# Another order of the engines' calls in a two-layer graph kernel

### Which function is being tuned?

```python
# layer 0
Xw = X @ Wv + bv
sj = Xw @ aw[:d, 0]
si = Xw @ aw[d:, 0]
e = leaky_relu(sj[:, None, :] + si[:, :, None] + ab[0], negative_slope=0.2)
alpha_matrix = A * exp(e)
transition = alpha_matrix / (sum(alpha_matrix, axis=-1, keepdims=True) + 1e-12)
for k in range(3):
    H = H + Xk @ Wk[k] + bk[k]
    Xk = einsum('bij,bjd->bid', transition, Xk)
h = relu(H)
# layer 1
weight = adj * exp(einsum('bqd,bkd->bqk', query, keyt))
weight = weight / sum(weight, axis=2, keepdims=True)
o = einsum('bqk,bkd->bqd', weight, value)
# the whole
x = layernorm(x + layer0(x, adj))
x = layernorm(x + layer1(x, adj))
```

### What was edited?

The four call lists are replaced. No call is added, dropped or changed, and no call moves to another engine; the loads and stores are issued as before. On ScalarE high_t(0) goes ahead of high_x(2), and high_w(3) ahead of high_w2(1). On VectorE score_columns comes first, and calls for the two graphs of a pair stand more often side by side. On TensorE u_x(0) and u_x(1) go ahead of z_(2) and z_(3), and vs(3), vs(4) ahead of o(2). The core of the diff, with the rest of each list left out:

```diff
@@ @block.gpsimd @@
-            low_w2(0); low_first_x(1); low_x(1); low_w(0); low_t(0); low_x(3); low_t(1); low_v_weights(1)
-            rstd1_(0); x1_bv_(0); alpha_(2); rstd1_(1); x1_bv_(1); low_wt(0); w(1); low_wt(1); low_t(3)
-            rstd2_(0); rstd1_(2); x1_bv_(2); rstd2_(1); rstd1_(3); low_wt(2); w(3); low_wt(3); w(4); low_wt(4)
-            w(5); rstd2_(2); low_wt(5); rstd2_(3); x1_bv_(3); w(6); w(7); low_wt(7); rstd2_(4); rstd2_(5)
-            rstd2_(6); rstd2_(7)
+            low_w2(0); low_first_x(1); low_x(1); low_w(0); low_t(0); low_t(1); rstd1_(0); low_x(3)
+            x1_bv_(0); low_v_weights(1); alpha_(2); rstd1_(1); x1_bv_(1); w(1); low_t(3); low_wt(0)
+            low_wt(1); rstd1_(2); x1_bv_(2); rstd2_(0); rstd2_(1); rstd1_(3); w(3); low_wt(2); low_wt(3)
+            w(4); low_wt(4); w(5); x1_bv_(3); low_wt(5); rstd2_(2); rstd2_(3); w(6); w(7); low_wt(7)
+            rstd2_(4); rstd2_(5); rstd2_(6); rstd2_(7)
@@ @block.scalar @@
-            high_w2(0); high_w2(1); high_first_x(0); high_first_x(1); high_w(3); high_w(1); high_x(1)
-            high_qk(0); high_z(0); high_qk(1); e(0); high_z(1); high_w(0); high_z(2); high_z(3); e(1)
-            high_x(2); high_t(0); high_x(3); high_u(0); high_m(); high_u(1); high_v_weights(0); high_t(1)
-            high_v_weights(1); high_u(2); high_z(4); high_z(5); high_u(3); e(2); high_x1t(0); high_z(6)
-            high_g(0); x1_(3); high_t(2); high_z(7); e(3); e_score_(0); high_u(4); high_v(0); high_wt(0)
-            high_u(5); high_x1t(1); e_score_(1); high_wt(1); high_t(3); high_v(1); y_out_(0); high_u(6)
...
+            high_w2(0); high_w(3); high_w2(1); high_first_x(0); high_first_x(1); high_w(1); high_z(0)
+            high_x(1); high_z(1); high_qk(0); e(0); high_qk(1); high_w(0); high_z(2); e(1); high_z(3)
+            high_t(0); high_u(0); high_u(1); high_m(); high_x(2); high_x(3); high_t(1); high_u(2); high_u(3)
+            high_v_weights(0); high_v_weights(1); high_x1t(0); e(2); high_z(4); high_z(5); high_g(0)
+            high_z(6); high_t(2); e_score_(0); e(3); high_u(4); high_u(5); high_wt(0); x1_(3); high_v(0)
+            e_score_(1); high_x1t(1); high_v(1); high_t(3); high_z(7); high_wt(1); high_g(1); x1_(5)
...
@@ @block.vector @@
-            low_w2(1); score_columns(); low_first_x(0); low_w(3); score_constants(); low_w(1); s_columns(0)
-            s_columns(1); low_qk(0); low_z(0); low_qk(1); s_columns(2); e_max_(0); s_columns(3); alpha_(0)
-            low_z(1); low_z(2); row_sum_eps_(0); row_inv_(0); low_z(3); e_max_(1); t_all_(0); alpha_(1)
-            split_biases(); low_x(2); row_sum_eps_(1); row_inv_(1); low_u(0); attention_columns(); low_u(1)
-            t_all_(1); low_m(); y1_(0); low_v_weights(0); stats1_(0); y1_(1); mean1(0); stats1_(1)
-            s_columns(4); mean1(1); var1(0); low_u(2); s_columns(5); low_z(4); x1_(0); x1_(1); low_z(5)
-            low_u(3); e_max_(2); y1_(2); low_x1t(0); stats1_(2); y1_(3); mean1(2); s_columns(6); stats1_(3)
-            row_sum_eps_(2); mean1(3); var1(1); row_inv_(2); low_z(6); shift1(3); x1_(2); t_all_(2)
...
+            score_columns(); low_w(3); low_first_x(0); low_w2(1); score_constants(); s_columns(0); low_w(1)
+            low_z(0); s_columns(1); low_z(1); low_qk(0); e_max_(0); alpha_(0); low_qk(1); s_columns(2)
+            s_columns(3); row_sum_eps_(0); row_inv_(0); t_all_(0); split_biases(); low_z(2); e_max_(1)
+            alpha_(1); low_u(0); low_u(1); attention_columns(); row_sum_eps_(1); row_inv_(1); low_x(2)
+            low_z(3); t_all_(1); y1_(0); y1_(1); stats1_(0); stats1_(1); mean1(0); mean1(1); var1(0)
+            low_m(); low_u(2); low_u(3); s_columns(4); x1_(0); x1_(1); s_columns(5); low_x1t(0); y1_(2)
+            e_max_(2); stats1_(2); y1_(3); stats1_(3); low_v_weights(0); row_sum_eps_(2); row_inv_(2)
+            mean1(2); low_g(0); s_columns(6); s_columns(7); low_z(4); mean1(3); var1(1); t_all_(2); low_t(2)
...
+            low_v(5); low_v(6); mean2(3); var2(2); low_last_g(0); low_last_g(1); var2(3); shift2(2); den_(4)
+            low_v(7); den_(5); den_inv_(4); den_inv_(5); o_scale_(4); shift2(3); o_scale_(5); y2_(4); y2_(5)
+            stats2_(4); stats2_(5); den_(6); low_wt(6); mean2(4); den_(7); den_inv_(6); den_inv_(7); var2(4)
+            mean2(5); o_scale_(6); o_scale_(7); var2(5); y2_(6); y2_(7); shift2(4); stats2_(6); stats2_(7)
+            mean2(6); var2(6); mean2(7); y_out_(5); var2(7); y_out_(6); y_out_(7)
@@ @block.tensor @@
-            score_weights(); score_bias(); z_(0); z_(1); spread_s(0); z_(2); z_(3); u_x(0); spread_s(1)
-            row_sum_(0); u_x(1); spread_inv(0); m_products(); u(0); row_sum_(1); u(1); u_x(2); spread_inv(1)
-            h_x(0); h(0); h_x(1); h(1); u(2); z_(4); z_(5); u_x(3); u(3); spread_s(2); h_x(2)
-            x1_transposes(0); h(2); h_x(3); h(3); z_(6); row_sum_(2); g_(0); spread_inv(2); z_(7); u_x(4)
-            spread_s(3); u_x(5); vs(0); u(4); u(5); x1_transposes(1); row_sum_(3); vs(1); o(0); spread_inv(3)
-            h_x(4); h(4); h_x(5); h(5); u_x(6); u(6); g_(1); o(1); u_x(7); u(7); h_x(6); h(6)
-            x1_transposes(2); h_x(7); h(7); vs(2); g_(2); vs(3); o(2); x1_transposes(3); vs(4); o(3); vs(5)
-            values(6); last_g(0); last_g(1); values(7); o(4); o(5); scores(6); scores(7); den_mm(6); den_mm(7)
-            o(6); o(7)
+            score_weights(); score_bias(); z_(0); z_(1); u_x(0); spread_s(0); u_x(1); z_(2); z_(3)
+            row_sum_(0); spread_s(1); spread_inv(0); m_products(); u(0); u(1); u_x(2); row_sum_(1); h_x(0)
+            h(0); spread_inv(1); h_x(1); h(1); u_x(3); u(2); u(3); z_(4); z_(5); h_x(2); spread_s(2)
+            x1_transposes(0); h_x(3); h(2); h(3); g_(0); row_sum_(2); z_(6); z_(7); spread_inv(2); vs(0)
+            spread_s(3); u_x(4); u(4); u_x(5); u(5); vs(1); row_sum_(3); x1_transposes(1); spread_inv(3)
+            h_x(4); h(4); h_x(5); h(5); o(0); o(1); g_(1); u_x(6); u(6); u_x(7); u(7); x1_transposes(2)
+            h_x(6); h_x(7); h(6); h(7); g_(2); vs(2); vs(3); vs(4); x1_transposes(3); o(2); o(3); vs(5)
+            values(6); last_g(0); last_g(1); values(7); o(4); o(5); scores(6); scores(7); den_mm(6)
+            den_mm(7); o(6); o(7)
```

More of the change, by code:

```diff
@@ L526, in y_out_ @@
                                      scale=rstd2[:, r, i:i + 1]).then_inc(y_out_set[g], 1)
-            high_w2(0); high_w2(1); high_first_x(0); high_first_x(1); high_w(3); high_w(1); high_x(1)
-            high_qk(0); high_z(0); high_qk(1); e(0); high_z(1); high_w(0); high_z(2); high_z(3); e(1)
-            high_x(2); high_t(0); high_x(3); high_u(0); high_m(); high_u(1); high_v_weights(0); high_t(1)
-            high_v_weights(1); high_u(2); high_z(4); high_z(5); high_u(3); e(2); high_x1t(0); high_z(6)
-            high_g(0); x1_(3); high_t(2); high_z(7); e(3); e_score_(0); high_u(4); high_v(0); high_wt(0)
-            high_u(5); high_x1t(1); e_score_(1); high_wt(1); high_t(3); high_v(1); y_out_(0); high_u(6)
[L535 to L538, removed]
+            high_w2(0); high_w(3); high_w2(1); high_first_x(0); high_first_x(1); high_w(1); high_z(0)
[4 more added lines that the diff above has]
+            e_score_(1); high_x1t(1); high_v(1); high_t(3); high_z(7); high_wt(1); high_g(1); x1_(5)
+            high_u(6); high_u(7); high_x1t(2); high_g(2); y_out_(0); e_score_(2); high_v(2); e_score_(3)
+            high_wt(2); high_v(3); high_wt(3); high_v(4); e_score_(4); high_x1t(3); high_wt(4); e_score_(5)
+            e_c_(6); high_v(5); high_v(6); high_last_g(0); high_wt(5); high_last_g(1); high_v(7); e_c_(7)
+            y_out_(2); e_score_(6); e_score_(7); high_wt(6); high_wt(7); y_out_(3); y_out_(4)
         @block.vector
@@ L846, in _ @@
-            t_all_(1); low_m(); y1_(0); low_v_weights(0); stats1_(0); y1_(1); mean1(0); stats1_(1)
-            s_columns(4); mean1(1); var1(0); low_u(2); s_columns(5); low_z(4); x1_(0); x1_(1); low_z(5)
-            low_u(3); e_max_(2); y1_(2); low_x1t(0); stats1_(2); y1_(3); mean1(2); s_columns(6); stats1_(3)
-            row_sum_eps_(2); mean1(3); var1(1); row_inv_(2); low_z(6); shift1(3); x1_(2); t_all_(2)
-            s_columns(7); low_g(0); low_t(2); low_z(7); e_max_(3); alpha_(3); w(0); low_u(4); low_v(0)
@@ L851, in _ @@
[L851 to L860, removed]
@@ L861, in _ @@
-            var2(5); o_scale_(7); stats2_(6); y2_(7); shift2(4); mean2(6); stats2_(7); var2(6); mean2(7)
-            var2(7); y_out_(5); y_out_(6); y_out_(7)
+            score_columns(); low_w(3); low_first_x(0); low_w2(1); score_constants(); s_columns(0); low_w(1)
+            low_z(0); s_columns(1); low_z(1); low_qk(0); e_max_(0); alpha_(0); low_qk(1); s_columns(2)
+            s_columns(3); row_sum_eps_(0); row_inv_(0); t_all_(0); split_biases(); low_z(2); e_max_(1)
+            alpha_(1); low_u(0); low_u(1); attention_columns(); row_sum_eps_(1); row_inv_(1); low_x(2)
@@ new lines, in _ @@
```

(15 more changed lines are left out.)

### What did one profiled run look like?

The page is one execution under the profiler, slowest core; times in us unless marked ns, Lnnn a source line. Parts: engine busy times, 40 slices in busy tenths (PEclk is TensorE's granted clock), DMA queues, the critical chain, the costliest instruction groups (busy, mean ns, idle before and its releaser), DMA issues.

```text
span 72.4 us, 1381 instructions; the slowest of 8 cores (69.5 to 72.4 us)
## 1 busy us (share of the span) xinstructions
PE 59.8 (83%) x426; PEld 55.9 (77%) x426; DVE 53.5 (74%) x197; ACT 36.0 (50%) x102; POOL 29.5 (41%) x51
## 2 busy tenths in 40 slices
PE   4986098999519999999999999999999999788100
PEld 1275096999519999999999999999999899676000
DVE  1002946884955739969788889989998999999970
ACT  5105538990257612490296934454357678852300
POOL 4003415070057090374317226330863458927350
PEclk9999965999999569999999999999999999999655
DMA  0968998999600000000000000020002000040044
GB/s 0 209 152 243 252 293 271 329 275 301 235 25 0 0 0 5 0 0 0 0 9 5 0 0 0 0 72 0 9 0 72 0 0 5 0 145 5 0 145 144
DMA packets 4651, 5.79 MB, mean 80 GB/s; under 512 B 609, under 2 KB 3108, under 8 KB 4644
## 3 DMA queue, kind: packets, MB, share of 16 engines
q1 hardware_dynamic: 4644, 5.71, 27.1%
HBM read 4.66 MB, written 1.05 MB: 79 GB/s over the span
## 4 chain that ended last, share of the span: by engine, by line
PE 46%; DVE 16%; SPq 13%; DMA 12%; issue 4%; ACT 2%; POOL 2%; POOLq 1%; DVEq 0%
PE layer L872 28%; DMA xt_in<-in_xt 12%; PE xg_bank L872 6%; PE vo_banks L872 6%; DVE y L806 4%; SPq L266 2%; DVE v_lo L767 2%; SPq L240 2%; DVE stats L813 2%; PE xg_bank L1012 2%; PE layer L991 2%; SPq L246 2%; POOL t_lo L332 1%; SPq L249 1%; DVE o_scale L796 1%
## 5 line engine op out<-in xcount | busy, mean ns | idle before, releaser
L872 PE MATMUL layer<-w_hi,xt_hi 128*128 128x256 f32 (+1 forms) x48 | 15.6, 325 | 2.4 <-DVE w_lo L592 2.4
L872 PE MATMUL layer<-w_hi,xt_lo 128*128 128x256 f32 (+1 forms) x48 | 14.4, 301 | 0.0
L872 PE MATMUL layer<-w_lo,xt_hi 128*128 128x256 f32 (+1 forms) x48 | 14.4, 300 | 0.0
L872 PEld LDWEIGHTS layer<-w_hi,xt_hi 128*128 128x128 f32 x48 | 10.1, 211 | 2.6 <-issue 2.5
L872 PEld LDWEIGHTS layer<-w_hi,xt_lo 128*128 128x128 f32 x48 | 10.0, 208 | 0.0
L872 PEld LDWEIGHTS layer<-w_lo,xt_hi 128*128 128x128 f32 x48 | 9.9, 207 | 0.0
L350 POOL TENSOR_TENSOR x_bv<-x,bv_all 128x256 f32<-128x256 f32 x8 | 5.9, 760 | 5.7 <-DVE y L806 3.1
L370 POOL TENSOR_TENSOR rstd<-var_eps,minus_half 128x1 f32<-128x1 f32 x8 | 4.5, 571 | 2.0 <-DVE var_eps L823 2.0
L332 POOL TENSOR_TENSOR t_lo<-t_all,t_hi 128x256 fp32r<-128x256 f32 x3 | 2.5, 823 | 6.7 <-ACT t_hi L447 6.7
L339 POOL TENSOR_TENSOR rstd<-var_eps,minus_half 128x2 f32<-128x2 f32 x4 | 2.8, 706 | 5.7 <-DVE var_eps L721 5.7
L573 DVE TENSOR_TENSOR w_lo<-wk_raw,w_hi 128x256 fp32r<-128x256 f32 x1 | 0.8, 819 | 5.7 <-ACT w_hi L387 5.7
(11 more groups left out here) (190 smaller groups left out, 209.8 us busy)
## 6 DMA issues: line engine op xcount, KB each, us to landing
wk_raw<-in_Wk SPq DMA_DIRECT2D x4, 256.0 KB, 5.7
x_in<-in_x SPq DMA_DIRECT2D x4, 256.0 KB, 8.1
out<-y_out SPq DMA_DIRECT2D x8, 128.0 KB, 1.7
xt_in<-in_xt SPq DMA_DIRECT2D x3, 256.0 KB, 7.8
adjt_in<-in_adjt SPq DMA_DIRECT2D x4, 128.0 KB, 7.5
wv0t_raw<-in_Wv0t SPq DMA_DIRECT2D x1, 256.0 KB, 3.0
xt_in<-in_xt SPq DMA_DIRECT2D x2, 128.0 KB, 4.6
wq_raw<-in_Wq SPq DMA_DIRECT2D x1, 256.0 KB, 6.3
```

Source lines behind the costliest of these rows:

```text
L872: last = mm(to, s, m, start=start and n == 0, stop=stop and n == len(terms) - 1, skip_group_check=True)
```

### What were the times without the change?

| | us |
|---|---|
| time before, median of 2 runs (75.62 to 75.95) | 75.79 |
| the profiled execution's own time | 74.2 |
| its span on the slowest core | 72.4 |
| spans of the 8 cores | 69.5 to 72.4 |
| busy: TensorE / VectorE / ScalarE / GpSimd | 59.8 / 53.5 / 36.0 / 29.5 |

### What was predicted before the run?

TensorE waiting for other engines' chains to about 30 us, then TensorE busy to 54.6 us, then VectorE bound the kernel; -2.33 - 0.8 - 0.4 + 1.0 = -2.5 us gave 73.3 us, range 71.2 to 75.1.

### What happened to the run time?

Run time went down by 4.5%.

The kernel after took 72.35 us (median of 11 runs, 71.54 to 72.69) beside 75.62 us for the kernel before (10 runs): ratio 0.9553, 95% interval 0.9503 to 0.9603. In some executions the cores of one die run at a lower clock and the time is longer; ratios leave these out, medians and ranges do not. In the profiled execution (71.9 us) the spans of the cores lie between 68.3 and 70.1 us; before they lay between 69.5 and 72.4 us.

The account below looks back on a forecast made before the run.

Parts of the forecast that it names:

- the tail: From 54.6 us on: pairing short calls and keeping two-operand ones from GpSimd's should give some 0.4 us.
- The stop that it named: TensorE idle before u(0) at 21.50 us, with high_t(0) behind high_x(2) on ScalarE; the swap removes its 2.33 us.
- The clock behind the stop: Granted clock 0.79 over 8 us behind the stop; kept up, up to 1.7 us back, of which 0.8 counted.
- One reading of the forecast: Up to about 30 us TensorE waits for chains that ScalarE, VectorE and GpSimd run for it.
- The early start: Earlier u_x needs w_lo and z_lo sooner and may leave a small stop elsewhere; no separate gain counted.
- What was taken back: New VectorE waits in the full stage and the tail, with 2.8 us of slack in each: 1.0 us taken back.

### Why was the prediction right on the gain and wrong on the tail?

The forecast was 73.3 us with a range of 71.2 to 75.1; the kernel took 72.35 us, ratio 0.9553 (0.9503 to 0.9603). The stop that it named is the main cause, but that the number came so near is partly luck, since two misses went opposite ways. In the profiled executions TensorE reached h(0), the product that ends layer 0 of the first graph, 4.15 us earlier on the slowest core (at 25.55 us before, at 21.40 after) where the forecast had 3.1, and gave 1.85 us of it back behind h(0) (0.83 up to the first den_mm and 1.02 in the tail) where the forecast had 0.6.

- **The main cause: one swap of two calls on ScalarE.** The forecast said that the split of the first transition matrix (high_t(0)) stood behind a cast that waited 3.14 us for a late load (high_x(2)), that TensorE stopped 2.33 us for it, and that the new order would remove the stop. This is shown both ways. With these two calls alone swapped in the old order the kernel took 73.13 us beside 75.94 us, ratio 0.9554 (0.9392 to 0.9715), by the medians 2.81 of the 3.27 us of the whole change. With the two swapped back in the new order it took 75.23 us in the lowest of four runs, beside 75.95 us (75.13 to 76.91), and TensorE stopped again, for 2.48 us on the slowest core. Nothing else in the new order gave a gain without it.

- **The clock behind the stop.** The forecast put 0.8 us on the lower granted clock (0.79 from 22 to 30 us). The direction is right: after the change the clock there is 1.00. The stop and its clock together were put at 3.1 us (2.33 + 0.8), and the swap alone gave 2.8 us (75.94 - 73.13). The two were not separated: no run held one of them fixed. What the runs show is that the one comes with the other: with only the first five calls of ScalarE and VectorE in the new order, so that TensorE starts earlier, the stops grew to 1.7 to 3.0 us on six cores, and on the slowest core the clock was 0.50 for 4 us behind its stop. One reading of the forecast was wrong: it let TensorE wait for other engines up to about 30 us, but from 22 to 30 us TensorE was busy 8.00 of 8.00 us, at the lower clock.

- **The early start was not priced.** The forecast took the earlier u_x as a risk and gave no gain to z_(0), which starts at 8.08 instead of 8.99 us on the slowest core. Alone in the old order, by the first five calls of ScalarE and VectorE, this start gave nothing (76.12 us beside 75.94 us, ratio 1.0043), because TensorE then waited for the same late load. With the swap in place it counts: taken back from the new order, the kernel took 73.32 us, ratio 0.968, where the new order had 0.9553, about 1 us more. This missing term has about the size of the 0.95 us by which the forecast was too high, but it does not account for it by itself, since the steps below cost more than was forecast.

- **The tail gave nothing back: this step failed.** The forecast gave 0.4 us to pairing short calls and keeping them clear of GpSimd's. The collisions do go: o_scale takes at most 160 ns where one took 445 ns, and VectorE is busy 51.2 us instead of 53.5 over the whole span. But from the first den_mm to the end of the span the slowest core needs 8.41 us instead of 7.39, and the other seven cores 7.7 to 7.9 instead of 7.3 to 7.5. VectorE's calls for the last pair of graphs show why, before:

```profile
66.73 0.48 DVE L806 SCALAR_TENSOR_TENSOR y<-layer,o_scale,x_bv 128x256 f32<-128x256 f32 x1
...
67.26 0.42 DVE L813 BATCH_NORM_STATS2 stats<-y 128x6 f32<-128x256 f32 x1
...
67.59 0.47 DVE L806 SCALAR_TENSOR_TENSOR y<-layer,o_scale,x_bv 128x256 f32<-128x256 f32 x1
...
68.14 0.40 DVE L813 BATCH_NORM_STATS2 stats<-y 128x6 f32<-128x256 f32 x1
...
68.86 1.37 DVE L838 TENSOR_SCALAR y_out<-y,mean_var,rstd 128x256 f32<-128x256 f32 x3
```

  and after:

```profile
63.92 0.48 DVE L806 SCALAR_TENSOR_TENSOR y<-layer,o_scale,x_bv 128x256 f32<-128x256 f32 x1 [0.40 <-PE layer L872]
64.57 0.48 DVE L806 SCALAR_TENSOR_TENSOR y<-layer,o_scale,x_bv 128x256 f32<-128x256 f32 x1 [0.16 <-PE layer L872]
...
65.04 0.75 DVE L813 BATCH_NORM_STATS2 stats<-y 128x6 f32<-128x256 f32 x2
...
66.88 0.93 DVE L838 TENSOR_SCALAR y_out<-y,mean_var,rstd 128x256 f32<-128x256 f32 x2 [0.38 <-POOL rstd L370]
```

  The old order put the first stats2 (the statistics of the layer norm) between the two y2 calls (y in the rows); in the new order both stats2 calls stand behind both y2 calls, and VectorE later waits 0.38 us for GpSimd's rstd. From the end of the last y2 to the end of the last y_out it is 2.16 to 2.17 us on the eight cores before and 2.75 to 2.76 after. With the new order only up to about 23 us, and so the old order here, it is 2.15 to 2.18 us. So pairing made the end 0.59 us longer, and on the seven cores it won about 0.2 us between the first den_mm and the last y2. On the slowest core that stretch grew too (3.36 us, before 3.05), at a granted clock of 0.57 in the tail instead of 0.67. No run put back the order of these calls alone.

- **What was taken back.** The forecast allowed 1.0 us for new waits of VectorE. From h(0) to the first den_mm it is 39.46 us before (25.55 to 65.01) and 40.29 us after (21.40 to 61.69), 0.83 us more, so the size was about right there; over the eight cores it is 38.9 to 39.5 us before and 40.3 after. The new order behind 23 us is not shown to be to blame: with the new order only up to there the kernel took 72.01 us (0.9462, 0.9366 to 0.9559, against 0.9553 for all of it), and its slowest core still needed 40.53 us (22.03 to 62.56), with a stop of 0.58 us of its own for t_lo of the second pair; its other cores needed 40.5 to 40.6. With the new order only behind 23 us it took 77.45 us, ratio 1.011 (0.9926 to 1.0293). In time, a cost of the second part is thus not set apart from nothing. One new wait is plain in the trace of the slowest core after (GpSimd, VectorE and TensorE, each from its own timeline):

```profile
25.68 1.28 POOL L318 TENSOR_TENSOR xt_lo<-xt_in,xt_hi 128x512 fp32r<-128x512 f32 x1
```

```profile
26.16 1.27 DVE L738 TENSOR_SCALAR x<-y,mean_var,rstd 128x256 f32<-128x256 f32 x2
27.36 0.15 DVE L639 TENSOR_TENSOR s_cols<-layer,s_const 128x4 f32<-128x4 f32 x1
```

```profile
27.56 0.43 PE L953 MATMUL sp_bank<-ident,s_cols 128*128 128x128 f32 x2 [0.41 <-DVE s_cols L639]
```

  GpSimd's low_x(3) was moved and now runs from 25.68 to 26.96 us. The first two x1_ calls of VectorE, which took 0.74 us before with no GpSimd call beside them (from 30.14 us), take 1.27 us against it; s_columns(5) stands behind them in the new order, and TensorE waits 0.41 us for it. The change thus made one new collision of the kind that it removes elsewhere. That this wait reaches the end was not tested.

- **Why a range was needed.** The execution profiled before, at 74.2 us, was shorter than all others: the median of 13 later runs is 75.94 us, with the slowest core at about 74 us and the median core at about 72.4. After, these are about 70.4 and 69.3 us. The stop and the clock behind it differ from core to core, and the slowest core sets the time. In the profiled execution before, the three cores that ended last (72.1 to 72.4 us) had stops of 1.53 to 2.33 us before u(0), one core had 0.80 us, and four (70.5 to 71.5 us) had none: there TensorE itself came to u(0) only at 21.0 to 21.2 us, with a granted clock of 0.50 to 0.52 from 12 to 15 us. Rows of one core of one execution gave the cause, but not quite its size.

### What carries over to other kernels?

An engine's in-order list is a queue: a call that waits for a late load holds every call behind it, so put the calls whose operands are on the chip ahead of the first one that waits for a transfer. Look for the one place where an engine stops; until that goes, making the work before it faster only makes the stop longer (76.12 us beside 75.94 us here), and once it is gone the same edit is worth about 1 us. Read a reordering by milestones, not by the busy time of an engine: VectorE was busy 2.3 us less in all, and the tail still grew, because a paired call on the last chain ran later.

### What did the runs show of the hardware?

In the rows shown here, a VectorE call that reads two tensors from SBUF is held until the GpSimd call that started before it ends. In the kernel before, GpSimd's xt_lo and VectorE's low part of eight columns overlap:

```profile
7.98 0.73 POOL L299 TENSOR_TENSOR xt_lo<-xt_in,xt_hi 128x256 fp32r<-128x256 f32 x1 [0.68 <-ACT xt_hi L402]
8.06 0.68 DVE L592 TENSOR_TENSOR w_lo<-w_cols,w_hi 128x8 fp32r<-128x8 f32 x1
```

VectorE's ends at 8.74 us, 0.03 us after GpSimd's at 8.71 us. In the kernel after, it starts 0.01 us before a call of GpSimd that overlaps it and takes its usual time:

```profile
6.61 0.17 DVE L592 TENSOR_TENSOR w_lo<-w_cols,w_hi 128x8 fp32r<-128x8 f32 x1 [0.83 <-ACT w_hi L412]
6.62 0.74 POOL L293 TENSOR_TENSOR w_lo<-wk_raw,w_hi 128x256 fp32r<-128x256 f32 x1 [5.14 <-ACT w_hi L387]
```

So in these rows 0.68 against 0.17 us goes with who starts first. The tiny call took four times its usual time; the 128x256 calls of VectorE held in the same way took about twice theirs (0.82 and 0.97 us against 0.41 and 0.42). The Trainium skill, page "SBUF — State Buffer", section "Who interferes with whom", says that a VectorE instruction with two SBUF inputs contends with a GpSimd instruction that reads SBUF, and that issue order decides who blocks; the four rows above agree. The same section counts tensor_scalar among the calls that can contend, when its operands allow a mode that takes both ports; the x1_ pair (tensor_scalar from SBUF) at 1.27 us beside GpSimd's low_x(3), against 0.74 us for the same pair before with no GpSimd call beside it, agrees.

The stop of TensorE has a second price. With only the early start of TensorE put into the old order, the six cores with a stop of 1.7 to 3.0 us went from u(0) to h(0) in 4.6 to 5.5 us, at a granted clock of 0.50 to 0.66 from 21 to 24 us; the other two, with 0.62 us and none, took 3.0 and 3.8 us at a clock of 1.00. It is not a rule by length alone: with the swap undone in the new order, one core with a stop of 1.68 us kept a clock of 1.00 and took only 2.7 us.
